# Layer 1 of a gated cross-attention and expert block: each quad's second norm gets its own chain, two experts' biases go in one 4-row product, SyncE loads weights first, and the engines' orders are placed anew

## The chip, the cores and the metric

The kernel runs on one core of a Trainium2 chip. The metric is the device time of one execution in microseconds (us). Five engines work from queues of their own and meet only at semaphores: TensorE (PE, with PEld for its weight loads), VectorE (DVE), ScalarE (ACT), GpSimd (POOL) and SyncE (SP), which here only issues transfers.

## The reference

The input `x` is 16 batches of 256 tokens with 128 features. Two layers follow each other, each an attention and an expert stage, both added to `x` through a gate. The change lies in the second layer (layer 1), which overlaps the end of layer 0:

```python
x = x + tanh(g_ffn[0])   * L0_ffn(layernorm(x))        # top 3 of 15 experts a token, and a shared one
x = x + tanh(g_xattn[1]) * L1_xattn(layernorm(x), ctx, ctx)   # 8 heads, 64 keys
x = x + tanh(g_ffn[1])   * L1_ffn(layernorm(x))

def L1_ffn(x):                         # k = 2 of 8 experts for a whole batch
    scores0 = x[:, 0, :] @ Wr + br     # the first token of a batch decides
    _, idx = top_k(scores0, 2)
    h = gelu(x @ W1[idx] + b1[idx])
    o = h @ W2[idx] + b2[idx]
    return sum(o over the 2 experts) / 2
```

## The kernel before, in words

A quad is four tiles of 128 tokens, so two batches; there are 8 quads (`NQ`), and 16 batches (`B`). The array `X` holds all tokens in SBUF. Layer 1 begins while the last outputs of layer 0's experts come in: POOL gathers them from `expert_rows` in 96 indirect transfers (L1900), 12 a quad, into two buffers; the gathers of quad n wait for `combine(n - 2)`.

For each quad the steps are these, with the engine and the line that a row shows. **Attention:** `combine` (DVE L2235, 12 instructions) adds the gathered rows; `first_norm` (DVE L269 and L273) takes mean and variance; `scales` (DVE L283 to L291, nine small instructions one after the other, each waiting for the last) works out the inverse root; `normalise` (ACT L308), `transpose_tokens` (PE L1923), `stage_tokens` (ACT L2094), `scores` (PE L1929 and L1932), `less_maximum` (DVE L2247, L2248), `exponentials` (ACT L2098), `probabilities` (DVE L2253 to L2256), `transpose_probabilities` (PE L1941), `stage_probabilities` (ACT L2103), `attention_output` (PE L1948), `add_attention` (DVE L2261). **Router:** `second_norm` (DVE), its chain of nine, `second_normalise` (ACT), `transpose_rows` (PE L1956), `high_half` (ACT L2112), `low_half` (DVE L2289), `router_scores` (PE L1962 to L1965), `choose` (DVE L2294 to L2296), which writes the experts of both batches to `idx1`.

**Experts, for each batch b:** SP waits for `choose`, and for each of two experts reads its number (L1888), issues the load of its weights (L1889, 129 KB) and of its bias row (L1891) on the same semaphore, `m_ld`; there are six buffers. `hidden(b)` (PE L1975 to L1977) waits for all four transfers; then `gelu` (ACT L2119), `hidden_high` (ACT L2126), `hidden_low` (DVE L2300), `outputs(b)` (PE: the biases L1987, the products L1991 to L1993), `add(b)` (DVE L2306) and a store (POOL L1907).

The order of the steps on each engine is written out by hand as a list of calls; an engine does nothing of a later call while an earlier one waits. For quads 2 to 6 the chain of `scales(n)` holds 8 columns: the first norm of quad n and the second norm of quad n - 2 together. `second_scales` exists for quads 5 to 7 alone. So the second norm of quads 0 to 4 waits for `scales` of the quad two further on.

Of the kernel before, what the change touches and what calls it, by code (L numbers as in the profile page):

```python
# [29 lines left out]
F16 = mybir.dt.float16  # L30
# [105 lines left out]
def build(nc, a, const, out):  # L136
    with ExitStack() as ctx:
# [1593 lines left out]
        with nc.Block() as block:  # L1731
# [85 lines left out]
            def _(act):  # L1817
# [26 lines left out]

        Yg = [AT[:, 1024 + NK * D * k:1024 + NK * D * (k + 1)].rearrange("p (c d) -> p c d", d=D) for k in range(2)]
        mh = [Gs[k][:, :, 0:HEADS] for k in range(2)]
        pTs = AT_s
        idx1 = sb("idx1", [TPB, NQ * K1], I32)

        diff = [tiles(AT[:, 256 * k:256 * k + 256]) for k in range(2)]  # L1850
        prob = [tiles(AT[:, 512 + 256 * k:768 + 256 * k]) for k in range(2)]
# [8 lines left out]
        bm16 = [spare[0:K1, 2048 + D * k:2048 + D * (k + 1)].bitcast(F16).rearrange("p (h d) -> p h d", h=2)  # L1860
                for k in range(MDEEP)]
        bias_one = spare[0:K1, 2048 + D * MDEEP:2048 + D * MDEEP + P // 2].bitcast(F16)

        with nc.Block() as block:
# [7 lines left out]
            m_ld = [sem(f"m1_weights_loaded{i}") for i in range(MDEEP)]  # L1872
            m_st, m_one = sem("m1_stored"), sem("m1_one")
            gat = [sem(f"a1_gathered{i}") for i in range(2)]
            T, A, O, TU, HB, YB = banks[0], banks[2], banks[3], banks[4], banks[5:7], banks[7]
            S, LG = banks[1][:, 0:TQ * L], TU[0:TPB, 0:E1]

            ALONE_FIRST = (0, 1, NQ - 1)

            @block.sync  # L1880
            def _(sp):
                sp.wait_ge(b2_kept, 16)
                for b in range(B):
                    n, k = b // TPB, b % TPB
                    after(sp, chosen, n)
                    after(sp, m_y, b - MDEEP)
                    for j in range(K1):
                        e = sp.value_load(idx1[k:k + 1, n * K1 + j:n * K1 + j + 1], min_val=0, max_val=E1 - 1)  # L1888
                        sp.dma_start(wm[b % MDEEP][:, j, :], ME[:, bass.ds(e, 1), :].rearrange("p o w -> p (o w)")  # L1889
                                     ).then_inc(m_ld[b % MDEEP], 16)  # L1890
                        sp.dma_start(bm16[b % MDEEP][j:j + 1, :, :].rearrange("p h d -> p (h d)"), bias_rows[bass.ds(e, 1), :]  # L1891
                                     ).then_inc(m_ld[b % MDEEP], 16)

            @block.gpsimd
            def _(pool):
                for n in range(NQ):
                    after(pool, combined, n - 2)
                    hold(pool, "pool")
                    for c in range(NK):
                        nc.gpsimd.indirect_dma_start(  # L1900
                            out=Yg[n % 2][:, c, :], out_offset=None, in_=expert_rows,
                            in_offset=bass.IndirectOffsetOnAxis(ap=places[:, n * NK + c:n * NK + c + 1], axis=0)
                        ).then_inc(gat[n % 2], 16)
                out_v = out.rearrange("b (t p) d -> p (b t) d", p=P)
                for b in range(B):
                    after(pool, m_x, b)
                    pool.dma_start(out_v[:, b * TPB:(b + 1) * TPB, :], xt(b)).then_inc(m_st, 16)  # L1907
                pool.wait_ge(m_st, 16 * B)

            @block.tensor  # L1910
            def _(pe):
# [7 lines left out]
                def transpose_tokens(n):  # L1919
                    after(pe, v_ready, n)  # L1920
                    after(pe, vT_ready, n - 1)
                    for j in range(TQ):
                        ins = nc.tensor.transpose(T[:, j * P:(j + 1) * P], ln_out[n % 2][:, j, :], ident)  # L1923
                    ins.then_inc(vT_psum, 1)

                def scores(n):
                    after(pe, vT_ready, n)
                    after(pe, less_max_ready, n - 1)
                    mm(S.rearrange("p (b t s) -> p b t s", b=2, t=TPB), sel16[:], keys_of(brow16, n), start=True, stop=False)  # L1929
                    for j in range(TQ):  # L1930
                        at = (n * 2 + j // TPB) * L
                        ins = mm(S[:, j * L:(j + 1) * L], xT_s[n % 2][:, j * P:(j + 1) * P], QK[:, at:at + L],  # L1932
                                 start=False, stop=(j == TQ - 1))
                    ins.then_inc(sc_psum, 1)

                def transpose_probabilities(n):
                    after(pe, prob_ready, n)
                    after(pe, pT_ready, n - 1)
                    hold(pe, "pe")
                    for j in range(TQ):  # L1940
                        ins = nc.tensor.transpose(A[0:L, j * P:(j + 1) * P], prob[n % 2][:, j, :], ident)  # L1941
                    ins.then_inc(pT_psum, 1)

                def attention_output(n):
                    after(pe, pT_ready, n)
                    after(pe, x_ready, n - 1)
                    for j in range(TQ):
                        ins = mm(O[:, j * D:(j + 1) * D], pTs[n % 2][:, j * P:(j + 1) * P], VO[:, n * 2 + j // TPB, :],  # L1948
                                 start=True, stop=True)
                    ins.then_inc(o_psum, 1)  # L1950

                def transpose_rows(n):
                    after(pe, ln2_ready, n)
                    after(pe, chosen, n - 1)
                    for j in range(TQ):
                        ins = nc.tensor.transpose(TU[:, j * P:(j + 1) * P], ln2[n % 2][:, j, :], ident)  # L1956
                    ins.then_inc(w_psum, 1)

                def router_scores(n):
                    after(pe, lo_ready, n)  # L1960
                    uh, ul = (uT[:, h, n * QTOK:(n + 1) * QTOK:SEQ] for h in range(2))
# [3 lines left out]
                    mm(LG, ones[0:1, 0:TPB], rows[0:1, 1, 0:E1], start=False, stop=True).then_inc(s_psum, 1)  # L1965
# [14 lines left out]
                def outputs(b):  # L1980
                    w, y = wm16[b % MDEEP], YB[:, 0:SEQ]
                    after(pe, m_lo, b)
                    after(pe, m_x, b - 1)
                    for t in range(TPB):
                        o = y[:, t * D:(t + 1) * D]
                        for h in range(2):
                            mm(o, bias_one, bm16[b % MDEEP][:, h, :], start=(h == 0), stop=False)  # L1987
                        for j in range(K1):
# [4 lines left out]
                            ins = mm(o, hl, wh, start=False, stop=(j == K1 - 1))  # L1993
# [8 lines left out]
                scores(1)  # L2002
                transpose_tokens(2)
                transpose_probabilities(1)
                scores(2)
                attention_output(1)
# [448 lines left out]
```

## Time and profile before

| | us |
|---|---|
| median of 3 runs | 551.49 |
| lowest and highest | 547.11, 553.48 |
| the profiled execution, its time | 550.5 |
| the profiled execution, its span | 548.7 |
| PE, DVE, ACT, POOL busy in it | 406.8, 375.7, 258.8, 274.3 |

The span is what the profile covers; 1.8 us of the execution lie around it. Every time of a row counts from the span's start. Layer 1's own work starts with the first `combine` at 367 us, so it holds the last third of the span. An engine's busy time there says less than the stretch in which it is busy, and what it waits for between.

### The profile page before, as it was taken

To read this page: it belongs to the slowest core of one execution; us is meant where nothing else is said; L and a number is where in the kernel's file an instruction comes from. 1 tells how busy PE (TensorE), PEld (TensorE's weight loads), DVE (VectorE), ACT (ScalarE), POOL (GpSimd) and SP (SyncE) were. 2 spreads that over 40 slices of the span, in tenths; PEclk is the share of its full clock that TensorE was granted. 3 is DMA by queue.
4 is the path that set the end of the run, shared out by engine and by line. 5 is a ranking of instruction groups with operands and counts; after the bars stand their busy time and mean duration, and the time that the engine had idled before them with its cause. 6 is when DMAs were issued, how large, how long until landed. Compare 5 with 4: busy or idle time off the path is not lost. (4 is left out here: it accounts for less than half of the span.)

```text
span 548.7 us, 10320 instructions
## 1 busy us (share of the span) xinstructions
PE 406.8 (74%) x2768; PEld 278.2 (51%) x2768; DVE 375.7 (68%) x1279; ACT 258.8 (47%) x559; POOL 274.3 (50%) x315
## 2 busy tenths in 40 slices
PE   1598899869884569989999999662434586479794
PEld 1274577645662223448877777221323364357462
DVE  2979588884788693747777776764558768768441
ACT  1689651630344332427776676322232466646441
POOL 3156401777736777503444444577777777401121
PEclk9859689686965586998999999895555556556565
DMA  7790000111101134127877685122111331211231
GB/s 216 223 246 6 1 11 6 58 49 58 49 29 40 53 107 139 38 47 141 175 168 169 167 164 143 51 53 53 52 52 51 92 92 51 85 49 58 79 98 48
DMA packets 68126, 47.55 MB, mean 87 GB/s; under 512 B 40091, under 2 KB 61707, under 8 KB 68075
## 3 DMA queue, kind: packets, MB, share of 16 engines
q1 hardware_dynamic: 55691, 22.93, 16.9%
q0 software_dynamic: 9952, 22.96, 14.9%
q10 hardware_dynamic: 2432, 1.05, 0.7%
q8 instruction: 24, 0.39, 0.3%
q14 instruction: 27, 0.22, 0.1%
HBM read 15.93 MB, written 18.62 MB: 63 GB/s over the span
## 5 line engine op out<-in xcount | busy, mean ns | idle before, releaser
L611 POOL DMA_INDIRECT sorted_rows<-hc,pos x96 | 96.0, 1000 | 67.5 <-DVEq L1102 39.4
L1900 POOL DMA_INDIRECT AT<-expert_rows,places x96 | 92.9, 967 | 32.2 <-issue 27.7
L1751 POOL DMA_DIRECT2D expert_rows<-AT x62 | 44.2, 714 | 73.7 <-ACT AT L1835 73.7
L1828 ACT ACTIVATE AT<-bank,WE 128x256 f32<-128x256 f32 x124 | 52.0, 470 | 31.4 <-PE bank L1772 30.4
L308 ACT ACTIVATE ln_out<-X,rs 128x128 f32<-128x128 f32 x64 | 26.3, 483 | 53.9 <-DVEq L2274 30.1
L1785 PE MATMUL bank<-WE,hcT 128*128 x248 | 50.7, 222 | 0.6 <-DVE hcT L1806 0.6
L1786 PE MATMUL bank<-WE,hcT 128*128 x248 | 48.9, 223 | 0.0
L1787 PE MATMUL bank<-WE,hcT 128*128 x248 | 47.9, 220 | 0.0
L1805 DVE TENSOR_SCALAR hcT<-AT 128x512 f16<-128x512 f32 x62 | 26.5, 427 | 27.2 <-ACT AT L1828 27.2
L1806 DVE SCALAR_TENSOR_TENSOR hcT<-AT,hcT 128x512 f16<-128x512 f32 x62 | 42.9, 692 | 2.1
L1907 POOL DMA_DIRECT2D out<-X x16 | 11.5, 724 | 61.0 <-DVE X L2306 56.7
L269 DVE BATCH_NORM_STATS2 stats<-X 128x6 f32<-128x128 f32 x128 | 27.9, 279 | 15.3 <-DMA X<-in_x 10.3
L2235 DVE SCALAR_TENSOR_TENSOR X<-AT,gk,X 128x128 f32<-128x128 f32 x96 | 27.4, 347 | 11.3 <-DMA AT<-expert_rows,places 10.6
L479 ACT ACTIVATE MT<-bank,cols 128x512 f32<-128x512 f32 x24 | 16.4, 687 | 29.4 <-PE bank L445 23.7
L1923 PE MATMUL bank<-cst,ln_out 128*128 128x128 f32 x32 | 8.8, 432 | 25.2 <-ACT ln_out L308 25.2
L1785 PEld LDWEIGHTS bank<-WE,hcT 128*128 128x128 f16 x248 | 24.2, 97 | 5.9 <-issue 1.6
L1786 PEld LDWEIGHTS bank<-WE,hcT 128*128 128x128 f16 x248 | 24.1, 97 | 4.2 <-issue 0.4
L2119 ACT ACTIVATE WE<-bank,hcT 128x256 f32<-128x256 f32 x32 | 13.4, 468 | 24.6 <-PE bank L1977 24.6
L1787 PEld LDWEIGHTS bank<-WE,hcT 128*128 128x128 f16 x248 | 24.4, 98 | 0.0
L1835 ACT COPY AT<-bank 128x256 f32<-128x256 f32 x62 | 23.1, 372 | 1.8 <-PE bank L1787 1.8
L1941 PE MATMUL bank<-cst,AT 128*64 128x128 f32 x32 | 7.7, 388 | 21.3 <-DVE AT L2256 21.2
L243 POOL TENSOR_TENSOR WE<-raw,WE 128x512 f16<-128x512 f32 x15 | 17.6, 1175 | 11.3 <-ACT WE L239 11.2
(316 smaller groups left out, 1195.5 us busy)
## 6 DMA issues: line engine op xcount, KB each, us to landing
expert_rows<-AT POOLq DMA_DIRECT2D x62, 128.0 KB, 2.9
hcT<-ME SPq DMA_DIRECT2D x32, 129.0 KB
out<-X POOLq DMA_DIRECT2D x16, 128.0 KB, 2.2
sorted_rows<-zeros SPq DMA_DIRECT2D x15, 128.0 KB
sorted_rows<-hc,pos POOLq DMA_INDIRECT x96, 2.2
AT<-expert_rows,places POOLq DMA_INDIRECT x96, 2.5
WE<-in_L_ffn_rW SPq DMA_DIRECT2D x1, 1024.0 KB, 9.3
WE<-in_L_ffn_rW SPq DMA_DIRECT2D x2, 512.0 KB, 8.4
```

Source lines behind the costliest of these rows:

```text
L269: ins = nc.vector.bn_stats(stats[:, j, :], x[:, j, :])
L308: ins = nc.scalar.activation(dst[:, j, :], x[:, j, :], ACT.Identity, bias=rs[par][:, 4, second * TQ + j:second * TQ + j + 1], scale=rs[par ...
L611: nc.gpsimd.indirect_dma_start(out=sorted_rows, out_offset=bass.IndirectOffsetOnAxis(ap=pos[:, n * NK + c:n * NK + c + 1], axis=0), in_=u1 ...
L1751: pool.dma_start(expert_rows[bass.ds(b * BLK, BLK), :].rearrange("(t q) d -> q t d", q=P), ys[k]).then_inc(x_st[k], 16)
L1785: mm(o, hh, wh, start=(c == 0), stop=False)
L1786: mm(o, hh, wl, start=False, stop=False)
L1787: ins = mm(o, hl, wh, start=False, stop=(c == 1))
L1805: lnk(nc.vector.tensor_scalar(hs[par][:, 0, :], hf[par], SH, None, ALU.mult))
L1806: nc.vector.scalar_tensor_tensor(hs[par][:, 1, :], hf[par], SH, hs[par][:, 0, :], ALU.mult, ALU.subtract).then_inc(x_lo, 1)
L1828: ins = nc.scalar.activation(hf[par][:, s], HB[par][:, s], ACT.Gelu, bias=bias[c], scale=UN1)
L1900: nc.gpsimd.indirect_dma_start(out=Yg[n % 2][:, c, :], out_offset=None, in_=expert_rows, in_offset=bass.IndirectOffsetOnAxis(ap=places[:, ...
L2235: ins = nc.vector.scalar_tensor_tensor(X[:, n * TQ + j, :], Yg[n % 2][:, c, :], gk[:, n * NK + c:n * NK + c + 1], X[:, n * TQ + j, :], ALU ...
```

## The change

All of it is in layer 1.

1. The chain over 8 columns is gone. `scales(u)` holds the first norm alone, and `second_scales(u)` is called for every quad (now called a unit, with the same four tiles). There are 16 chains in place of 11.
2. The bias of an expert, a high and a low half, lies in two rows of 128 in place of one row of 256, so two experts' biases are four rows. One product with a 4-row weight and a moving operand of 256 columns (the 128 columns read twice) sets both tiles of a batch, in place of four 2-row products of 128 columns. It stands ahead of the wait for `hidden_low`.
3. SP reads both experts' numbers of a batch in one load and issues the weights of both batches of a quad before the four bias transfers. The biases have semaphores of their own, `m_bl`, for which only `outputs` waits.
4. The lists of calls on PE, ACT and DVE are written in another order.

```diff
-        bm16 = [spare[0:K1, 2048 + D * k:2048 + D * (k + 1)].bitcast(F16).rearrange("p (h d) -> p h d", h=2)
-                for k in range(MDEEP)]
-        bias_one = spare[0:K1, 2048 + D * MDEEP:2048 + D * MDEEP + P // 2].bitcast(F16)
+        bm16 = [spare[0:2 * K1, 2048 + D // 2 * k:2048 + D // 2 * (k + 1)].bitcast(F16) for k in range(MDEEP)]
+        bias_one = spare[0:2 * K1, 2048 + D // 2 * MDEEP:2048 + D // 2 * MDEEP + P // 2].bitcast(F16)
...
-                for b in range(B):
-                    n, k = b // TPB, b % TPB
-                    after(sp, chosen, n)
-                    after(sp, m_y, b - MDEEP)
-                    for j in range(K1):
-                        e = sp.value_load(idx1[k:k + 1, n * K1 + j:n * K1 + j + 1], min_val=0, max_val=E1 - 1)
-                        sp.dma_start(wm[b % MDEEP][:, j, :], ME[:, bass.ds(e, 1), :].rearrange("p o w -> p (o w)")
-                                     ).then_inc(m_ld[b % MDEEP], 16)
-                        sp.dma_start(bm16[b % MDEEP][j:j + 1, :, :].rearrange("p h d -> p (h d)"), bias_rows[bass.ds(e, 1), :]
-                                     ).then_inc(m_ld[b % MDEEP], 16)
+                for u in range(NU):
+                    after(sp, chosen, u)
+                    chosen_experts = {}
+                    for k, b in enumerate(batches(u)):
+                        at = idx1[k:k + 1, u * K1:(u + 1) * K1]
+                        experts = nc.values_load_multi_w_load_instructions(
+                            at, engines=[mybir.EngineType.SP], min_val=0, max_val=E1 - 1,
+                            skip_runtime_bounds_check_because="the index of a column of the scores")[1]
+                        after(sp, m_y, b - MDEEP)
+                        for j, e in enumerate(experts):
+                            sp.dma_start(wm[b % MDEEP][:, j, :], ME[:, bass.ds(e, 1), :].rearrange("p o w -> p (o w)")
+                                         ).then_inc(m_ld[b % MDEEP], 16)
+                        chosen_experts[b] = experts
+                    for b in batches(u):
+                        for j, e in enumerate(chosen_experts[b]):
+                            sp.dma_start(bm16[b % MDEEP][2 * j:2 * j + 2, :],
+                                         bias_rows[bass.ds(e, 1), :].rearrange("o (h d) -> (o h) d", h=2)
+                                         ).then_inc(m_bl[b % MDEEP], 16)
...
                 def hidden(b):
                     w = wm16[b % MDEEP]
-                    pe.wait_ge(m_ld[b % MDEEP], (b // MDEEP + 1) * 16 * 2 * K1)
                     after(pe, m_hf, b - 2)
+                    after(pe, lo_ready, unit_of[b])
+                    pe.wait_ge(m_ld[b % MDEEP], (b // MDEEP + 1) * 16 * K1)
...
                 def outputs(b):
                     w, y = wm16[b % MDEEP], YB[:, 0:SEQ]
+                    after(pe, m_x, b - 1)
+                    pe.wait_ge(m_bl[b % MDEEP], (b // MDEEP + 1) * 16 * K1)
+                    mm(y.rearrange("p (t d) -> p t d", t=TPB), bias_one,
+                       bm16[b % MDEEP].rearrange("p (o d) -> p o d", o=1).broadcast_to([2 * K1, TPB, D]), start=True, stop=False)
                     after(pe, m_lo, b)
-                    after(pe, m_x, b - 1)
                     for t in range(TPB):
                         o = y[:, t * D:(t + 1) * D]
-                        for h in range(2):
-                            mm(o, bias_one, bm16[b % MDEEP][:, h, :], start=(h == 0), stop=False)
                         for j in range(K1):
                             hh, hl = (hs[b % 2][:, h, j * SEQ + t * P:j * SEQ + (t + 1) * P] for h in range(2))
                             wh, wl = (w[:, j, (2 + h) * D:(3 + h) * D] for h in range(2))
                             mm(o, hh, wh, start=False, stop=False)
                             mm(o, hh, wl, start=False, stop=False)
-                            ins = mm(o, hl, wh, start=False, stop=(j == K1 - 1))
+                            ins = mm(o, hl, wh, start=False, stop=(t == TPB - 1 and j == K1 - 1))
                     ins.then_inc(m_y, 1)
...
+                def second_scales(u):
+                    after(dve, ln2_ready, u - 2)
+                    unit_roots(u, TQ).then_inc(second_done, 1)
...
-                def scales(n):
-                    after(dve, v_ready, n - 2)
-                    norms = 1 if n in ALONE_FIRST else 2
-                    if norms == 2:
-                        after(dve, ln2_ready, n - 4)
-                    link(chain_of(n % 2, slice(0, norms * TQ)))
-                    dve.sem_inc(first_done, 1)
-                    if norms == 2:
-                        dve.sem_inc(second_done, 1)
...
                 scales(1)
                 add_attention(0)
                 second_norm(0)
+                second_scales(0)
+                less_maximum(1)
                 combine(2)
                 first_norm(2)
                 scales(2)
-                less_maximum(1)
                 probabilities(1)
+                low_half(0)
+                choose(0)
+                add_attention(1)
+                second_norm(1)
+                second_scales(1)
                 combine(3)
+                first_norm(3)
+                scales(3)
+                low_half(1)
                 less_maximum(2)
-                add_attention(1)
-                first_norm(3)
+                hidden_low(0)
+                hidden_low(1)
+                choose(1)
                 probabilities(2)
-                second_norm(1)
-                scales(3)
-                low_half(0)
+                add(0)
+                combine(4)
+                less_maximum(3)
+                first_norm(4)
+                scales(4)
                 add_attention(2)
...
```

Queues of SP. The two pieces show the first quad of layer 1's experts, before and in the change; `hcT<-ME` is a load of weights, `WE<-bias_rows` one of a bias, and an ISA row is arithmetic on an address or number. The second piece begins behind the first load of numbers (L1904).

```order
L1888 TENSOR_LOAD idx
L1888 ISA x2
L1889 ISA
L1889 DMA hcT<-ME 128x258
L1891 ISA
L1891 DMA WE<-bias_rows 1x256
L1888 TENSOR_LOAD idx
L1888 ISA x2
L1889 ISA
L1889 DMA hcT<-ME 128x258
L1891 ISA
L1891 DMA WE<-bias_rows 1x256
```

```order
L1909 ISA
L1909 DMA hcT<-ME 128x258
L1909 ISA
L1909 DMA hcT<-ME 128x258
L1904 TENSOR_LOAD idx
L1909 ISA
L1909 DMA hcT<-ME 128x258
L1909 ISA
L1909 DMA hcT<-ME 128x258
L1914 ISA
L1914 DMA WE<-bias_rows 2x128
```

Before, the piece is one batch, and a second like it follows; now two batches' weights stand ahead of the first of four bias transfers.

On DVE, behind `add_attention(0)` (L2261 before, L2342 now), the first quads read as follows, before and in the change.

```order
L2261 SCALAR_TENSOR_TENSOR X<-bank,tg,X 128x512
L269 BN_STATS stats<-X 128x6 x4
L273 BN_AGGR mv<-stats 128x2 x4
L2235 SCALAR_TENSOR_TENSOR X<-AT,gk,X 128x128 x12
L269 BN_STATS stats<-X 128x6 x4
L273 BN_AGGR mv<-stats 128x2 x4
L283 TENSOR_SCALAR rs<-mv 128x8
L286 TENSOR_SCALAR rs<-rs 128x8
```

```order
L2342 SCALAR_TENSOR_TENSOR X<-bank,tg,X 128x512
L2307 BN_STATS stats<-X 128x6 x4
L2311 BN_AGGR mv<-stats 128x2 x4
L283 TENSOR_SCALAR rs<-mv 128x4
L286 TENSOR_SCALAR rs<-rs 128x4
L288 SCALAR_TENSOR_TENSOR rs<-rs 128x4
L289 TENSOR_TENSOR rs<-rs 128x4
L290 SCALAR_TENSOR_TENSOR rs<-rs 128x4
L288 SCALAR_TENSOR_TENSOR rs<-rs 128x4
L289 TENSOR_TENSOR rs<-rs 128x4
L290 SCALAR_TENSOR_TENSOR rs<-rs 128x4
L291 SCALAR_TENSOR_TENSOR rs<-mv,rs 128x4
```

The chain of quad 0's second norm moved from behind `combine(2)` (L2235) to the place right behind its statistics.

On PE, around `transpose_probabilities(5)` (L1941 before, L1988 now): before, it stands ahead of `hidden(4)` (L1975); now `scores(6)` and `hidden(5)` stand ahead of it, and `hidden(4)` ahead of those.

```order
L1956 MATMUL bank<-cst,KmT 128x128 x4
L1923 MATMUL bank<-cst,ln_out 128x128 x4
L1941 MATMUL bank<-cst,AT 64x128 x4
L1975 MATMUL bank<-uT,hcT 128x256
```

```order
L1976 MATMUL bank<-brow,sel 128x256
L1979 MATMUL bank<-QK,xT_s 128x64 x4
L2025 MATMUL bank<-uT,hcT 128x256
L2026 MATMUL bank<-uT,hcT 128x256
L2027 MATMUL bank<-uT,hcT 128x256
L2025 MATMUL bank<-uT,hcT 128x256
L2026 MATMUL bank<-uT,hcT 128x256
L2027 MATMUL bank<-uT,hcT 128x256
L1988 MATMUL bank<-cst,AT 64x128 x4
```

What moved is one batch's hidden product and one quad's scores to ahead of the point at which quad 5's probabilities are transposed; `router_scores(3)` and `outputs(3)` moved there too, by the lists.

## Rows read from the trace of the kernel before

**Rows 1.** The page, busy times and costliest groups.

```profile
PE 406.8 (74%) x2768; PEld 278.2 (51%) x2768; DVE 375.7 (68%) x1279; ACT 258.8 (47%) x559; POOL 274.3 (50%) x315
...
L1900 POOL DMA_INDIRECT AT<-expert_rows,places x96 | 92.9, 967 | 32.2 <-issue 27.7
```

**Rows 2.** Windows: length, busy time (instructions) of PE, PEld, DVE, ACT, POOL, clock.

```profile
367.00:476.28 109.28, 52.47 (x249) 38.26 (x249) 74.34 (x302) 44.71 (x89) 82.21 (x86) 0.54 0.24 66
476.28:526.82 50.54, 42.46 (x269) 30.00 (x269) 33.91 (x133) 27.25 (x55) 4.27 (x6) 0.57 0.20 65
526.82:548.70 21.88, 13.33 (x110) 8.32 (x108) 5.50 (x10) 5.03 (x10) 4.98 (x7) 0.66 0.22 70
...
502.60:508.20 5.60, 5.01 (x49) 3.57 (x47) 4.59 (x19) 4.73 (x12) 0.72 (x1) 1.00 0.27 89
```

**Rows 3.** Timeline of POOL: start, us, instruction; the last gather.

```profile
471.00 0.95 POOL L1900 DMA_INDIRECT AT<-expert_rows,places  x1 [0.30 <-issue]
```

**Rows 4.** Chain of waits, at a quad's last gather: start, us, what.

```profile
394.75 2.51 DMA AT<-expert_rows,places
```

**Rows 5.** Timeline of DVE: combines, a chain of 8 columns, `choose` of quads 0, 7.

```profile
402.56 0.17 DVE L283 TENSOR_SCALAR rs<-mv 128x8 f32<-128x8 f32 x1
...
427.32 0.16 DVE L2296 CAST idx<-i 2x2 int32<-2x2 uint32 x1
...
476.28 3.48 DVE L2235 SCALAR_TENSOR_TENSOR X<-AT,gk,X 128x128 f32<-128x128 f32 x12
...
526.66 0.16 DVE L2296 CAST idx<-i 2x2 int32<-2x2 uint32 x1
```

**Rows 6.** Timeline of DVE: a chain's first and last; from `less_maximum(5)` to `choose(2)`.

```profile
372.17 0.17 DVE L283 TENSOR_SCALAR rs<-mv 128x4 f32<-128x4 f32 x1
373.77 0.16 DVE L291 SCALAR_TENSOR_TENSOR rs<-mv,rs 128x4 f32<-128x4 f32 x1
...
470.39 0.42 DVE L2247 TENSOR_REDUCE Gs<-bank 128x32 f32<-128x256 f32 x1 [0.24 <-DVE rs L291]
471.64 0.28 DVE L2296 CAST idx<-i 2x2 int32<-2x2 uint32 x1
```

**Rows 7.** Timeline of PE: hidden, scores, attention output, router, outputs, hidden.

```profile
477.11 0.40 PE L1975 MATMUL bank<-uT,hcT 128*128 128x256 f16 x1 [0.82 <-DMA WE<-bias_rows]
...
478.50 0.39 PE L1929 MATMUL bank<-brow,sel 33*128 33x256 f16 x1
...
480.72 2.07 PE L1948 MATMUL bank<-VO,MT 64*128 64x128 f32 x8
482.72 0.17 PE L1962 MATMUL bank<-wr,uT 128*2 128x8 f16 x1
...
483.00 0.39 PE L1987 MATMUL bank<-WE 2*128 2x128 f16 x2
483.32 0.29 PE L1991 MATMUL bank<-hcT,WE 128*128 128x128 f16 x1
...
485.00 0.42 PE L1975 MATMUL bank<-uT,hcT 128*128 128x256 f16 x1
```

**Rows 8.** Chain of waits: SP's first number for quad 2, its last bias transfer.

```profile
471.96 0.45 SPq L1888
...
535.02 1.45 DMA WE<-bias_rows
```

**Rows 9.** Timeline of SP's queue: quad 2's first weights and bias, last weights.

```profile
472.80 0.49 SPq L1889 DMA_DIRECT2D hcT<-ME  x1
473.49 0.32 SPq L1891 DMA_DIRECT2D WE<-bias_rows  x1
...
478.94 0.49 SPq L1889 DMA_DIRECT2D hcT<-ME  x1
```

**Rows 10.** Timeline of PE, end: `hidden(15)` and `outputs(15)`.

```profile
536.52 0.36 PE L1975 MATMUL bank<-uT,hcT 128*128 128x256 f16 x1 [1.45 <-DMA WE<-bias_rows]
...
540.76 0.37 PE L1987 MATMUL bank<-WE 2*128 2x128 f16 x2 [0.67 <-DVE X L2306]
```

More of the change, by code:

```diff
@@ new lines, in scores @@
+                def scores(u):
+                    after(pe, less_max_ready, u - 1)
+                    after(pe, vT_ready, u)
+                    nb, b0, w = len(batches(u)), batches(u)[0], width(u)
+                    keys = brow16[:, b0 * L:(b0 + nb) * L].rearrange("p (b o s) -> p b o s", b=nb, o=1).broadcast_to(
+                        [L_ROWS, nb, TPB, L])
+                    mm(S[:, 0:w * L].rearrange("p (b t s) -> p b t s", b=nb, t=TPB), sel16[:], keys, start=True, stop=False)
+                    for j in range(w):
+                        at = (b0 + j // TPB) * L
+                        ins = mm(S[:, j * L:(j + 1) * L], xT_s[u % 2][:, j * P:(j + 1) * P], QK[:, at:at + L],
+                                 start=False, stop=(j == w - 1))
@@ new lines, in transpose_rows, with router_scores @@
+                def transpose_rows(u):
+                    after(pe, chosen, u - 1)
+                    after(pe, ln2_ready, u)
+                    for j in range(width(u)):
+                        ins = nc.tensor.transpose(TU[:, j * P:(j + 1) * P], ln2[u % 2][:, j, :], ident)
+                    ins.then_inc(w_psum, 1)
+                def router_scores(u):
+                    after(pe, lo_ready, u)
+                    nb, at = len(batches(u)), UNITS[u][0] * P
+                    LG = TU[0:nb, 0:E1]
+                    uh, ul = (uT[:, h, at:at + width(u) * P:SEQ] for h in range(2))
@@ new lines, in low_half, with choose @@
+                def low_half(u):
+                    at, w = UNITS[u][0] * P, width(u) * P
+                    hi, lo = (uT[:, h, at:at + w] for h in range(2))
+                    after(dve, hi_ready, u)
+                    nc.vector.scalar_tensor_tensor(lo, TU[:, 0:w], SU, hi, ALU.mult, ALU.subtract).then_inc(lo_ready, 1)
+                def choose(u):
+                    nb = len(batches(u))
+                    v, i = v8[u % 2][0:nb, 0, :], i8[u % 2][0:nb, 0, :]
+                    after(dve, s_psum, u)
+                    link(nc.vector.max(v, TU[0:nb, 0:E1]))
+                    link(nc.vector.max_index(i, v, TU[0:nb, 0:E1]))
+                    nc.vector.tensor_copy(idx1[0:nb, u * K1:(u + 1) * K1], i[:, 0:K1]).then_inc(chosen, 1)
@@ L2349, in _ @@
+                low_half(2)
                 probabilities(4)
[L2350 to L2356 removed]
+                add(2)
+                less_maximum(5)
                 combine(6)
                 first_norm(6)
+                choose(2)
                 scales(6)
[L2360 to L2361 removed]
@@ L2381, in _ @@
+                add(5)
+                hidden_low(7)
                 add_attention(6)
                 second_norm(6)
+                low_half(5)
+                probabilities(7)
+                add(6)
+                choose(5)
                 second_scales(6)
-                add(4)
-                low_half(5)
-                hidden_low(6)
+                hidden_low(8)
+                add(7)
                 add_attention(7)
                 second_norm(7)
-                choose(5)
```

472 lines of the change are left out of this document (240 added, 232 removed).

## The prediction, as it went on record

> **What bounds the kernel now.** The page's busy times [rows 1] name no engine: PE is busy 74% of the whole span, and layer 1 is only its last third. So I read the windows next, cut at the two events that divide layer 1: the start of the last `combine`, and the end of the last `choose` [rows 2, 5].
>
> *First stretch, 367.0 to 476.3 us.* POOL's gathers set the pace. All 96 are issued 0.967 + 0.30 us apart without a pause [rows 1], the last at 471.00 [rows 3], and one lands 2.51 us after its start [rows 4]. So the last quad's rows are there at 473.5, and no order of the other engines can bring `combine(7)` ahead of that. It starts at 476.28, 2.8 us later. PE is busy 52.5 of 109.3 us here and DVE 74.3 [rows 2]; both have room.
>
> *Second stretch, 476.3 to 526.8 us.* POOL has nothing to gather. PE is busy 42.5 of 50.5 us at a mean granted clock of 0.57 [rows 2], which is mostly the lower of its two levels, 1.2 GHz (0.50), with a piece at 2.4 GHz (1.00) [rows 2]. DVE is busy 33.9. PE bounds this stretch: it works off experts of batches whose quads were attended to long before. What stands in this stretch that could have been done in the first is the kernel's loss.
>
> *Why it stands there.* Quad 0's experts are chosen at 427.5 [rows 5], some 60 us after its first `combine`. The second norm waits for the chain of the quad two further on [the eight-column chain at 402.56, rows 5], and `low_half` and `choose` stand behind further quads' attention. Experts 4 and 5, of quad 2, are chosen at 471.9 [rows 6], and `hidden(4)` runs only at 477.11 [rows 7].
>
> *End, 526.8 to 548.7 us.* SP takes a number, a weight load and a bias load, four times one after the other; `hidden(15)` starts when the last bias has landed, having waited 1.45 us [rows 8, 10], and 12.2 us later the span is over.
>
> **The change, part by part.**
>
> *Separate chains.* A chain of nine takes from 372.17 to 373.93, 1.8 us, and 2.0 with its link to the next step [rows 6]. 16 chains in place of 11 add 5 x 2.0 = 10 us to DVE, all of it in the first stretch (quads 5 to 7 had their own already). With `less_maximum(6)` and one more `choose`, which also move ahead of `combine(7)`, about 0.9 and 0.7 us (both steps stand in the 1.5 us from 470.39 to 471.92, [rows 6]), DVE's work before `combine(7)` grows by 11.6 us, against 109.3 - 74.3 = 35 us without a busy DVE. What hides it is the wait for gathers. If all of it lay on the path, `combine(7)` would come 11.6 later; if none of it, it could come up to 2.8 earlier. I followed the new list over the last quads with the durations of these rows: `combine(6)` is bound to its gathers (last landing 12 x 1.26 = 15.1 us before the last, at 458.4), and 16.1 us of DVE work stand between its start and `combine(7)`: combine 3.6, norm 1.5, `choose` 0.7, chain 2.0, and then, by the same steps' lengths elsewhere in the trace, about 8.3 for an attention add, `low_half`, a norm, a chain, a `choose`, the probabilities and a maximum. So 474.6: **-1.7**, near the gathers' limit.
>
> *New order.* By the lists, `hidden(4)`, `hidden(5)`, `scores(6)`, `router_scores(3)` and `outputs(3)` leave PE's second stretch for the first, `hidden(12)` leaves it for the end, and `outputs(10)` enters it. From the rows of the timeline [rows 7]: a hidden product takes 1.39 us (477.11 to 478.50), scores 2.22 (to 480.72), router scores 0.28, outputs 2.00 (483.00 to 485.00). So 3 x 1.39 + 2.22 + 0.28 + 2.00 = 8.7 leaves, and 1.7 enters: -7.0. Those moved to the first stretch, 7.3 us, run there in PE's 57 idle us. If the stretch is set by quad 7's own sequence rather than by PE's work, this gives nothing; if the idle 8.1 us shrink as well, it can give more, down to DVE's own work there: 33.9 less the 1.6 moved out, so 32.3 in place of 50.5, which is -18.
>
> *Biases in one product.* A pair of the 2-row products takes 0.32 us (483.00 to 483.32, [rows 7]), 0.65 for a batch. The trace has no 4-row product of 256 columns; its nearest row is the keys' product of 33 rows and the same columns, which issues the next after 0.32 at the low clock. A hidden product of that width goes at 1.39 / 6 = 0.23. I take 0.31: -0.34 a batch, bounds 0 (if it takes as long as the four) and -0.65 (hidden in the wait for `hidden_low`). Six batches (4 to 9) in the second stretch: **-2.0**, making its sum **-9.0**. What hides the four products elsewhere needs no price.
>
> *SP.* The last weights of quad 2 are issued 478.94 - 471.96 = 6.98 us after its first number [rows 8, 9]. Now two loads of numbers and four of weights precede it: 0.84 to the first weights (471.96 to 472.80) and 0.69 to whatever is issued next (473.49), [rows 8, 9], so about 2.1 a batch and 3.6 at the fourth weights: 3.4 earlier. The biases follow in about 4 x 0.45 (0.32 of issue each, [rows 9], and an address) and land 1.45 later, some 7.5 us after the first number; `outputs(14)` stands behind `hidden(15)`, later than that, so they delay nothing. At the end PE then has, ahead of `hidden(15)` and without a wait, hidden products 12 to 14 and outputs 11 to 13; 3 x 1.39 + 3 x 1.66 = 9.2 us after `router_scores(7)`, whose end is some 0.7 ahead of that of `choose(7)`, 526.1, where it takes 10.4 now (to 536.52, [rows 10]). So -1.2, and -0.7 for the last two batches' biases (both are on the path: `outputs(15)` waits for `add(14)`, [rows 10]): **-1.9**, bounds 0 and -4.1.
>
> *Reordered waits on a semaphore* of one engine cost nothing: each call waits for the same events as before, and what is queued behind them is the call itself.
>
> *Sum:* -1.7 - 9.0 - 1.9 = -12.6. The profiled execution took 550.5, so 537.9; the median of the runs is 1.0 above it, so 538.9, and I say **539**.
>
> **The clock.** The piece at 2.4 GHz, 502.6 to 508.2, did 5.0 us of PE work [rows 2]; at 1.2 GHz it would take some 5 us more. The rest of the stretch, though 80% busy and more, stayed at the low level. Were the piece lost, the sum would be -7.6; were all of it at the high level, PE would no longer bound. I take it as unchanged, since about as dense a stretch remains. The Trainium skill (TensorE: Matmul & The Clock Gate, Part 1: The HAM clock gate) says that a gate grants the array half its pulses after it has idled and all of them after it has been kept busy. That rule speaks against a change that takes products out of a stretch, and would make it -7.6; the row of 42.5 busy us at 0.57 shows that being busy most of the time did not suffice here, so there is little to lose.
>
> **Rivals.**
>
> 1. *Quad 7's own sequence sets the second stretch.* From `combine(7)` to `choose(7)` 22 steps on three engines follow each other, and work taken out beside them becomes idle PE. Or the fast piece goes. For it: PE idles 8 us there already. Against it: 84% busy. The first gives -1.7 - 2.0 - 1.9 = -5.6, so 545.9; the second -7.6, 543.9. Some of both: 543 to 549. Chance 0.22.
> 2. *DVE becomes the bound of the first stretch, and the kernel is slower.* The five extra chains and what is moved up stand on DVE ahead of `combine(7)`; DVE does nothing of a later call while an earlier waits, and the new list interleaves more quads. It decides from the point at which more than 14 of the 35 free us can't be used: then 11.6 comes whole before `combine(7)`. The second stretch, set by quad 7, gives only its biases, 2.0, and the end 1.9: +11.6 - 2.0 - 1.9 = +7.7, so 559. Against it: the gathers leave DVE waiting at each `combine`. Chance 0.09.
> 3. *More than the sum.* The waits in the second stretch shrink with the work, or more of it is granted 2.4 GHz: down to DVE's 32.3 us, it would be -18.2 in place of -9.0, so 530. Chance 0.06.
> 4. *The earlier experts only queue.* `hidden(4)` and `hidden(5)` wait on `choose(2)`, which is now behind `combine(6)`; were they late by 3 us, PE's order would hold up `scores(6)` behind them, and half of the moved 7.3 us is lost: 543. It is within my case's own range.
>
> **The numbers.** My own case has 0.63, with 533 to 544. The range 533 to 550 takes in rival 1 and leaves out rivals 2 and 3, with an edge of the first on each side. A change of 1% (5.5 us) is about what a measurement of this kernel can tell from none. Faster by over 1% is under 546: my case, rival 3 and a third of rival 1, 0.76. Within 1%: the rest of rival 1 and a bit of rival 2, 0.15. Slower: 0.09.
>
> **What the profile after would show.** The last gather is still issued near 471, and the last `combine` starts at 474 to 476; at 480 or later, DVE is the bound and rival 2 holds. `choose(0)` ends near 409 in place of 427.5, `choose(2)` near 465. `choose(7)` ends near 516 (474.6 + 50.5 - 9.0); at 520 or later rival 1 holds. PE busy in that stretch falls from 42.5 to about 33. The wait of `hidden(15)` is gone, and SP's fourth weights come 3.6 us after its first number. The prediction is wrong if PE's idle time in the second stretch grows by as much as its work shrinks.

## The result, and the profile after

The changed kernel takes 529.28 us (median of 4 runs, 527.93 to 530.42); the kernel before, run beside it, 549.64 (4 runs). The ratio is 0.9623, with a 95% interval of 0.9554 to 0.9692: 20 us less. That is 10 us under the 539 that was forecast, and 4 us under the lower end of the range, 533. About 2 of the 10 are not the sum's: the forecast started from 551.5 for the kernel before, which took 549.6 beside the changed one. The profiled execution took 527.93 us, with a span of 526.1. A few executions lie over 1.5% above the fastest of their kernel; all ratios below are of the others, the medians of all.

Cut at the same events as [rows 2], the windows of the changed kernel read so (length, busy time and instructions of PE, PEld, DVE, ACT and POOL, then the granted clock):

```profile
365.18:471.32 106.14, 57.76 (x275) 43.24 (x276) 82.58 (x352) 44.32 (x89) 81.15 (x86) 0.53 0.25 69
471.32:508.66 37.34, 27.89 (x219) 21.50 (x217) 32.38 (x127) 27.29 (x54) 4.91 (x8) 0.82 0.25 81
508.66:526.10 17.44, 9.17 (x86) 6.29 (x84) 4.83 (x9) 5.87 (x12) 4.70 (x7) 0.79 0.29 92
```

| piece of the span | before | after | difference | forecast |
|---|---|---|---|---|
| to the first `combine` | 367.0 | 365.2 | -1.8 | 0 |
| first stretch, to the last `combine` | 109.3 | 106.1 | -3.1 | -1.7 |
| second stretch, to the last `choose` | 50.5 | 37.3 | -13.2 | -9.0 |
| end | 21.9 | 17.4 | -4.4 | -1.9 |

The first row is no work of the change: over the kernels run here the first `combine` starts anywhere between 365.2 and 371.4. The second stretch is where most came from. It holds 27.9 us of PE work in place of 42.5, at a granted clock of 0.82 in place of 0.57, and DVE is busy in 32.4 of its 37.3 us, so DVE is the engine to suspect as the bound now; two experiments below test it.

What each engine waits for in that stretch says the same (who waited for whom: us in total, times, longest); the first fence is of the kernel before, the second of the changed one.

```profile
DVE X L2306 <- PE bank L1993: 6.9, 3, 3.8
DVE Gs L2253 <- ACT AT L2098: 3.8, 1, 3.8
PE bank L1975 <- DMA WE<-bias_rows: 3.4, 3, 2.0
```

```profile
PE bank L1967 <- ACT ln_out L2140: 4.5, 1, 4.5
PE bank L2011 <- DVE uT L2357: 3.1, 3, 1.7
DVE WE L2369 <- ACT WE L2188: 1.4, 3, 0.6
DVE X L2342 <- PE bank L1995: 0.6, 1, 0.6
```

Before, DVE waited 6.9 us for the outputs (L1993) and 3.8 for the exponentials, and PE 3.4 for bias transfers. After, DVE's largest sums of waits are 1.4 and 0.6 us, and it is PE that waits, for what stands behind DVE.

The marks by which the prediction was to be read, on DVE's timeline of the changed kernel (the `choose` of quads 0, 2 and 7 by its cast, and the last `combine`), and the last gather on POOL's:

```profile
406.53 0.16 DVE L2365 CAST idx<-i 2x2 int32<-2x2 uint32 x1
...
461.97 0.16 DVE L2365 CAST idx<-i 2x2 int32<-2x2 uint32 x1
...
471.32 3.49 DVE L2299 SCALAR_TENSOR_TENSOR X<-AT,gk,X 128x128 f32<-128x128 f32 x12
...
508.50 0.16 DVE L2365 CAST idx<-i 2x2 int32<-2x2 uint32 x1
```

```profile
468.49 0.95 POOL L1926 DMA_INDIRECT AT<-expert_rows,places  x1 [0.30 <-issue]
```

If the last gather takes the 2.51 us of [rows 4], it lands at 468.49 + 2.51 = 471.0, and the last `combine` starts 0.3 us later, where it was 2.8 us late before [rows 3 to 5]. Its row shows no wait, though: from 461.97 on the timeline shows no wait of DVE, which comes to `combine(7)` just as the gathers are in, so both end there together. Five more chains, a maximum and a `choose`, 8.2 us of busy DVE more, cost this stretch nothing.

On SP's queue, the last quad's loads:

```profile
505.24 3.00 SPq L1909 DMA_DIRECT2D hcT<-ME  x4
508.43 1.60 SPq L1914 DMA_DIRECT2D WE<-bias_rows  x4
511.14 2.99 SPq L1909 DMA_DIRECT2D hcT<-ME  x4
514.32 1.59 SPq L1914 DMA_DIRECT2D WE<-bias_rows  x4
```

Four weights take 3.0 us from the first issue, four biases 1.6. But quad 7, chosen at 508.66, gets its first weights only at 511.14, because quad 6, chosen 4.2 us before it, is still being served. The chain of waits that ended last shows the same: it leaves DVE at `choose(6)`, not at `choose(7)`, and runs through SyncE's queue up to `hidden(14)`.

```profile
504.28 0.17 DVE idx L2365
504.46 0.64 SPq L1904
...
511.14 0.50 SPq L1909
511.79 1.98 DMA hcT<-ME
...
513.91 0.27 PE bank L2025
```

### The profile page after: what moved, and what is told of

The parts are those of the page before. It is cut to its first block and busy times, and to the rows that moved or that the text cites. A ratio compares the mean times of both kernels' runs of the same rounds, so it can differ in the third digit from the quotient of the medians.

```text
span 526.1 us, 10165 instructions
## 1 busy us (share of the span) xinstructions
PE 389.0 (74%) x2720; PEld 270.8 (51%) x2720; DVE 383.5 (73%) x1324; ACT 259.4 (49%) x559; POOL 272.4 (52%) x315
## 5 line engine op out<-in xcount | busy, mean ns | idle before, releaser
L1785 PE MATMUL bank<-WE,hcT 128*128 x248 | 50.6, 222 | 0.6 <-DVE hcT L1806 0.6
L1967 PE MATMUL bank<-cst,ln_out 128*128 128x128 f32 x32 | 8.0, 397 | 23.6 <-ACT ln_out L2140 23.6
L308 ACT ACTIVATE ln_out<-X,rs 128x128 f32<-128x128 f32 x32 | 13.2, 482 | 23.6 <-DVE rs L291 23.6
L269 DVE BATCH_NORM_STATS2 stats<-X 128x6 f32<-128x128 f32 x64 | 14.0, 279 | 13.9 <-DMA X<-in_x 11.2
L243 POOL TENSOR_TENSOR WE<-raw,WE 128x512 f16<-128x512 f32 x15 | 17.4, 1158 | 11.4 <-ACT WE L239 11.3
L443 PE MATMUL bank<-uT,S 128*128 128x512 f16 (+1 forms) x32 | 14.8, 463 | 11.2 <-DVE tab L1636 5.2
L2140 ACT ACTIVATE ln_out<-X,rs 128x128 f32<-128x128 f32 x32 | 13.2, 482 | 20.0 <-DVE rs L291 19.9
```

Of the source, the lines that this page charges most:

```text
L1785: mm(o, hh, wh, start=(c == 0), stop=False)
L2140: ins = nc.scalar.activation(dst[:, j, :], xu(u)[:, j, :], ACT.Identity, bias=rs[u % 2][:, 4, at:at + 1], scale=rs[u % 2][:, 1, at:at + 1])
```

## The experiments

Each was compared with the kernel before on the same chip. There are several chips, on which the kernel before has medians of 549.5 (e1 to e4), 552.2 (f1 to f4) and 551.3 (g1 to g4), so kernels are to be compared by their ratios and not by their medians. The lengths of the three stretches are those of the profiled execution: first, second, end. The last column, layer 1, is their sum. It leaves out what lies ahead of the first `combine`, which no edit touches and which differs by up to 6.2 us between the profiled executions.

| kernel | median us | ratio, 95% interval | first | second (clock) | end (clock) | layer 1 |
|---|---|---|---|---|---|---|
| before | 549.6 | | 109.3 | 50.5 (0.57) | 21.9 (0.66) | 181.7 |
| the change | 529.3 | 0.9623 (0.9554 to 0.9692) | 106.1 | 37.3 (0.82) | 17.4 (0.79) | 160.9 |
| e1, old lists | 539.4 | 0.9828 (0.9746 to 0.9909) | 107.5 | 45.9 (0.64) | 16.8 (0.93) | 170.2 |
| e2, old biases | 536.0 | 0.9764 (0.9686 to 0.9843) | 106.3 | 39.2 (0.69) | 17.4 (0.86) | 162.8 |
| e3, old SyncE | 542.2 | 0.9873 (0.9796 to 0.9949) | 106.3 | 39.9 (0.69) | 23.9 (0.75) | 170.1 |
| e4, lists and chains alone | 543.7 | 0.9869 (0.9775 to 0.9964) | 107.4 | 41.7 (0.66) | 23.8 (0.50) | 172.9 |
| f1, SyncE and biases alone | 537.8 | 0.9778 (0.9713 to 0.9843) | 106.7 | 45.0 (0.66) | 16.9 (0.88) | 168.6 |
| f2, chains doubled | 536.1 | 0.9709 (0.9661 to 0.9757) | 106.1 | 42.7 (0.70) | 17.1 (0.90) | 166.0 |
| f3, before, filler on PE | 550.3 | 0.9983 (0.9952 to 1.0013) | 109.0 | 50.6 (0.64) | 23.2 (0.50) | 182.7 |
| f4, the change, filler on PE | 530.4 | 0.9605 (0.9558 to 0.9651) | 106.0 | 37.1 (0.87) | 17.9 (0.79) | 161.0 |
| g1, SyncE alone | 543.8 | 0.9823 (0.9743 to 0.9904) | 107.2 | 46.6 (0.57) | 21.5 (0.66) | 175.3 |
| g2, biases alone | 548.6 | 0.9949 (0.9912 to 0.9986) | 109.2 | 48.2 (0.68) | 21.0 (0.74) | 178.4 |
| g3, short chains | 529.9 | 0.9620 (0.9561 to 0.9680) | 106.7 | 34.3 (0.92) | 20.0 (0.72) | 161.0 |
| g4, GpSimd loads the last batch | 532.4 | 0.9666 (0.9588 to 0.9744) | 106.1 | 37.6 (0.68) | 17.8 (0.79) | 161.4 |

**Parts undone in the changed kernel.** e1 puts back the old lists of calls; the second chain is a call of its own in the old place.

```diff
                 scales(2)
+                second_scales(0)
                 less_maximum(1)
```

> The change with the old lists of calls on PE, ACT and DVE; the second chain is separate but stands right behind scales(n) two quads further on, where the joint chain stood. Biases in one product and SyncE's weights first stay. Theory A (the lists are the gain: they take 7 us of PE work out of the second stretch and leave DVE as its bound): 540 to 546, choose(0) near 427 again, second stretch 46 us or more at a clock under 0.65. Theory B (biases and SyncE's order are the larger part): under 537. Rival C (the separate chains themselves cost on DVE): over 549.

It kept 1.7% of the 3.8%. Lists and the place of the chains are worth some 2%, 11 us (9.3 by layer 1), and the second stretch is where: 45.9 us in place of 37.3, `choose(0)` at 428 again. Theory A's time and stretch came within 0.6 us of their lower ends (539.4 for 540, 45.9 for 46), but its reading, that the lists are nearly all, did not hold: nearly half of the gain was still there.

e2 puts back the four bias products of a batch, behind the wait for `hidden_low`.

```diff
-                    mm(y.rearrange("p (t d) -> p t d", t=TPB), bias_one,
-                       bm16[b % MDEEP].rearrange("p (o d) -> p o d", o=1).broadcast_to([2 * K1, TPB, D]), start=True, stop=False)
...
+                        for h in range(2):
+                            mm(o, bias_one, bm16[b % MDEEP][:, h, :], start=(h == 0), stop=False)
```

> The change with the four 2-row products a batch in the place and layout of before; all else as in the change. If PE bounded the second stretch, 9 batches from there to the end cost 0.34 us or more each: +3 us or more, 532 to 534. Theory A (DVE bounds the second stretch, PE has room): +0.5 to +2 us, only at the last batches, 529.5 to 531.

The two measures disagree. The ratio puts the product at 1.4% of the time in this company, over the 534 and the 531 at which the two expectations end, but its interval touches that of the change. The profiled execution (530.9 us), the fastest of the four, shows 1.9 us in layer 1, which is theory A's 0.5 to 2. The size stays open between the two.

e3 puts back SyncE's old order and the wait of `hidden` for all four transfers.

```diff
-                        experts = nc.values_load_multi_w_load_instructions(
...
+                        e = sp.value_load(idx1[k:k + 1, n * K1 + j:n * K1 + j + 1], min_val=0, max_val=E1 - 1)
+                        sp.dma_start(wm[b % MDEEP][:, j, :], ME[:, bass.ds(e, 1), :].rearrange("p o w -> p (o w)")
+                                     ).then_inc(m_ld[b % MDEEP], 16)
+                        sp.dma_start(bm16[b % MDEEP][2 * j:2 * j + 2, :],
...
                     pe.wait_ge(m_ld[b % MDEEP], (b // MDEEP + 1) * 16 * K1)
+                    pe.wait_ge(m_bl[b % MDEEP], (b // MDEEP + 1) * 16 * K1)
```

> The change with SyncE reading one number at a time and a bias transfer behind each weight load, hidden waiting for all four; the biases' product stays. SyncE's fourth weights come 3.4 us later. Theory A: the last quad is on the path with its loads, so +2 to +5 us, 531 to 534. If SyncE's order is a large part through earlier experts everywhere: +6 or more.

It was 2.5% over the change, some 14 us: by its ratio the largest single part. By layer 1 it is 9.2 us, as much as e1's 9.3; 4.0 us more lie ahead of the first `combine`, where the edit changes nothing. Its hidden products wait 14.9 us for bias transfers and 4.1 for weights, those of the change 1.7 in all. With the new lists the end is 23.9 us long. Its timeline of PE shows the last hidden products, batches 12 to 15, each waiting for SyncE (in brackets the wait and what ended it):

```profile
516.23 0.27 PE L2019 MATMUL bank<-uT,hcT 128*128 128x256 f16 x1 [1.51 <-DMA hcT<-ME]
520.79 0.37 PE L2019 MATMUL bank<-uT,hcT 128*128 128x256 f16 x1 [2.14 <-DMA hcT<-ME]
524.94 0.27 PE L2019 MATMUL bank<-uT,hcT 128*128 128x256 f16 x1 [1.00 <-DMA WE<-bias_rows]
528.93 0.27 PE L2019 MATMUL bank<-uT,hcT 128*128 128x256 f16 x1 [2.18 <-DMA WE<-bias_rows]
```

They start 4.0 to 4.6 us apart, which is SyncE's pace for two experts (some 1.95 us each) and not PE's. The new lists bring the last two choices to within 4.2 us of each other, and at that pace a quad takes SyncE 7.8 us.

e4 undoes both.

> Both undone together: only the separate chains and the new lists are left of the change. Theory A: the sum of the two single costs, 532 to 537, so still two thirds or more of the gain of 20. Theory B: 540 or more.

Its ratio equals that of e3, so with the new lists and without SyncE's new order no gain of the one bias product can be told; that PE waits for SyncE either way would explain it. Separate chains and lists alone are worth 1.3% (0.4 to 2.3), a third of the gain, not two thirds. Theory A's sum of the single costs fell, and theory B's 540 or more came: the parts need each other.

**Parts alone on the kernel before.** f1 takes SyncE's order and the biases together, g1 SyncE's alone, g2 the bias product alone; chains and lists are the old ones.

> The kernel before with SyncE's new order and the biases in one product; chains and lists as before. Against the run with old lists (539.4) it lacks only the separate chains. If those cost DVE time that is on the path: under 538. If a separate chain in the old place costs nothing, being hidden by the gathers: 539 to 541, a gain of 10 from SyncE and biases alone. The prediction's price of the two was 3.9, so 545.

> The kernel before with SyncE's new order alone: numbers read in one load, weights of a quad ahead of its biases, hidden waiting for the weights alone. The biases stay four products. If SyncE's order is the larger part of the 12 us that the two give: 541 to 544. If its 13 us in the changed kernel come only from the new lists, which bring the last two choices 4 us apart: 548 or more.

> The kernel before with the biases in one product ahead of the wait for hidden_low, SyncE as before. By the prediction 9 batches at 0.34 us from the last combine to the end: 3 us less, 548. If it only becomes waiting for SyncE, as in the pair e3 and e4: within 1 us of the kernel before.

The two together give 2.2%, 12 us, where the prediction had 3.9. g1 gives 1.8% of it (1.0 to 2.6) and g2 0.5% (0.1 to 0.9): by the ratios they add up on the old lists. By layer 1 g1 gives 6.4 us. SyncE's order acts in the second stretch, 46.6 us in place of 50.5, and in the first, 107.2 in place of 109.3, and hardly at the end. The waits of the hidden products for a load or a bias over layer 1, before and in g1, are these:

```profile
PE bank L1975 <- DMA WE<-bias_rows: 9.1, 6, 2.2
```

```profile
PE bank L1989 <- DMA hcT<-ME: 1.1, 2, 0.6
```

Eight of the 9.1 us are gone. In g2, where SyncE is the old one, they rise to 13.1: part of what the one product saves is only waited for. Between e1 and f1 lie, of the engines' work, only the separate chains in their old place; the intervals overlap, so what five chains cost by themselves is under what these runs can tell.

**What bounds the second stretch.** f2 works out the second chains of quads 5 to 7 twice; g3 leaves three of the nine instructions out of every chain of layer 1.

```diff
+                    if u >= 5:
+                        link(unit_roots(u, TQ))
                     unit_roots(u, TQ).then_inc(second_done, 1)
```

> The change with the second chains of quads 5, 6 and 7 worked out twice: 3 x 2.0 = 6 us more work for DVE between the last combine and the last choose, none elsewhere. Theory A (DVE bounds the second stretch): the stretch grows by 5 to 6 us, 534 to 536. Theory D (it is quad 7's own sequence that sets it): only the chain of quad 7 and what it delays counts, +2 to +3. Theory E (PE bounds it): 0 to +1.

> The change with one refinement step in place of two in each of layer 1's 16 chains, which leaves three of nine instructions out (the norms are less exact): 0.6 us less DVE work a chain, 2.4 us in the second stretch. If DVE sets that stretch: it falls by 2 to 2.4 us, with 0.6 to 1 more ahead of it at most, 526 to 527.5. If not: no change, 529.

For some 6 us of DVE work more the second stretch grows by 5.4 us (37.3 to 42.7), which leaves theories D (2 to 3) and E (0 to 1) out; the time grows by 0.9%, 5 us. For 2.4 us less it shrinks by 3.1 (to 34.3), 0.7 more than was taken out. So DVE's work sets its length, from both sides. In g3 the time as a whole stayed (529.9), and 2.5 us were given back in the end, 20.0 in place of 17.4 us. Its timeline of PE shows `hidden(14)` waiting for its weights:

```profile
513.87 0.37 PE L2025 MATMUL bank<-uT,hcT 128*128 128x256 f16 x1 [1.88 <-DMA hcT<-ME]
```

In the change it waits 0.86. Counted from `choose(7)`, `hidden(14)` starts 5.84 us later here and 5.25 in the change, as its weights land 0.6 later (2.56 us in place of 1.98, from an issue at the same distance). From `hidden(14)` to `hidden(15)` it then takes 2.95 us in place of 1.89, for the same products, since that piece is granted 0.50 in g3 and 1.00 in the change:

```profile
513.87:516.82 2.95, 2.95 (x20) 2.06 (x20) 0.00 (x0) 1.44 (x3) 0.00 (x0) 0.50 0.31 97
```

```profile
513.91:515.80 1.89, 1.84 (x19) 1.28 (x20) 0.80 (x2) 1.01 (x3) 0.72 (x1) 1.00 0.42 140
```

These two are 1.7 of the 2.5 us. At the end, then, PE's clock is on the path. Whether the granted clock there is lower in every execution of g3, one profile of each doesn't say.

**The clock.** f3 and f4 add products whose results nothing reads where PE waits, 24 behind `scores(5)` in the kernel before, 36 ahead of `transpose_tokens(7)` in the changed one.

```diff
+                    for _ in range(n):
+                        mm(T[:, 0:SEQ], ident16[:], uT[:, 0, 0:SEQ], start=True, stop=True)
```

> The kernel before with 24 extra products of 256 columns (5.1 us at 1.2 GHz, results unused) on PE behind scores(5), where it waits 5.8 us for the choice of quad 2. Theory F (what PE did just before decides the clock of the second stretch, and the clock is a part of the gain): the granted clock of the second stretch rises from 0.57 to over 0.7 and the time falls by 2 to 6 us, 543 to 547. If the clock isn't moved by it: 549 to 551.

> The change with 36 extra products of 256 columns (3.9 us at 2.4 GHz, results unused) on PE between hidden(7) and transpose_tokens(7), where it waits 4.5 us. Theory F: the clock stays at 1.00 through 480 to 500 and the second stretch falls by 1 to 2 us if PE is still on the path there, by nothing if DVE alone sets it; 527 to 529.5. If the products make PE late: 531.

Both raised the mean granted clock of the second stretch, from 0.57 to 0.64 and from 0.82 to 0.87, and neither moved the time. In f4 that is what a stretch bound by DVE should do. In f3 PE's busy time fell from 42.5 to 40.4 us and the stretch stayed at 50.6: PE only waited longer, so PE's own work was not all of what bounded the kernel before either. For the changed kernel the profile of g4, described below, says more. Its second stretch has the same 219 products, was granted 0.68 and is as long:

```profile
474.12:511.73 37.61, 31.95 (x219) 24.09 (x218) 32.60 (x127) 27.60 (x55) 5.52 (x8) 0.68 0.26 84
```

PE is busy 32.0 us there in place of 27.9, in 37.6 in place of 37.3 us. So the clock of 0.82 is no condition of the short stretch. What a clock above 0.64 would be worth in the kernel before stays open.

**One more version.** g4 lets GpSimd read the numbers of batch 15 and load its weights and biases, behind `store(9)`.

```diff
+                    after(pool, chosen, u)
+                    at = idx1[k:k + 1, u * K1:(u + 1) * K1]
+                    experts = nc.values_load_multi_w_load_instructions(
+                        at, engines=[mybir.EngineType.Pool], min_val=0, max_val=E1 - 1,
...
                 store(9)
+                load_last(B - 1)
```

> The change with GpSimd reading the numbers and loading the weights and biases of batch 15, behind store(9), so that SyncE has seven loads fewer ahead of the end. SyncE issues batch 15's second weights 9 us after it begins quad 6, the last choice being 4.2 us after the one before. Theory: SyncE's queue sets the start of hidden(15); with GpSimd it can start 1 to 2.5 us earlier, the time falls by 1 to 2 us, 527.5. If GpSimd's slower loads land late: 530 or more.

No gain: layer 1 takes 161.4 us in place of 160.9. `hidden(14)`, still SyncE's, starts 5.2 to 5.3 us behind the last `choose` in both kernels, and `hidden(15)` stands behind it and `outputs(13)` in PE's list, 1.9 us later in both: batch 15's own loads were not what it waited for. No version here beats the change.

## Why the prediction was right or wrong

**Gathers as the limit of the first stretch: held.** `combine(7)` came 0.3 us behind its gathers; the stretch shrank by 3.1 us, the forecast being 1.7 with a bound of 2.8. The work put on DVE (11.6 us forecast, 8.2 by its busy time) was hidden, as costed, and rival 2, the slower one, did not come: DVE idled 23.6 us there. But DVE came to `combine(7)` without a wait, so no room was left at that point. That this gain belongs to chains and lists was too narrow: SyncE's order alone brings 2.1 us of it (g1). Rival 4 did not come either: `hidden(4)` and `hidden(5)` waited for no load.

**SyncE's order: the step that failed.** The prediction priced it for the last quad only, as -1.2 of the -1.9 at the end, and put it at nothing in the second stretch, without a reason. Alone it is worth 1.8% by the ratio, some 10 us, and 6.4 in layer 1 (g1), of which 3.9 in the second stretch; in the changed kernel some 14 us by the ratio and 9.2 in layer 1 (e3). Two things were missed. The trace of before had the 9.1 us in six waits of `hidden` for bias transfers, shown above, of which 3.4 lie in the second stretch and 1.45 at the end; two of them stand in the prediction's rows (0.82, [rows 7], and 1.45, [rows 10]), and only the last entered its sum. In layer 1 the chain of waits that ended last in the kernel before goes through a bias transfer of SyncE four times, three of them ahead of the end:

```profile
435.16 1.45 DMA WE<-bias_rows
...
475.73 1.33 DMA WE<-bias_rows
...
516.60 1.36 DMA WE<-bias_rows
...
535.02 1.45 DMA WE<-bias_rows
```

And the prediction took SyncE's time as a latency from one choice on, not as the pace of a queue: once the lists bring two choices to 4.2 us from each other, the old order's 7.8 us a quad is the bound of the end. The length itself was right: 3.6 us to the fourth weights were expected, and the timeline gives 511.14 + 2.99 - 0.49 less the load's start at 510.08, so 3.6.

**Second stretch: right in kind, too small.** The moved PE work was priced at -7.0. Lists and chains together are worth 7 us alone (e4) and 9 to 11 beside the rest (the change against e1), of which 8.6 in this stretch. It went to 37.3 us, not 41.5, and SyncE's order accounts for 2.6 of the 4.2 between them (e3). That PE bounded this stretch before was too strong: in f3 its work fell by 2.1 us and nothing moved. Now DVE's work bounds it. The prediction had that work as 32.3 us; the row has 32.4, and the stretch is 5 us longer than that. It was the floor of rival 3, "more than the sum", which got a chance of 0.06 and is the case that came. That its figure, 530, is also the time measured is in part luck: it had 18.2 us from this stretch, which gave 13.2, while the end gave 2.5 more than forecast and the piece ahead of the first `combine` 1.8. The prediction's own case added three terms as if each left the others' waits in place.

**One bias product: size right, worth dependent on its company.** At the low level it takes 0.32 us where 0.31 was expected, against 0.65 for the four; in the changed kernel's timeline of PE:

```profile
422.20 0.39 PE L2034 MATMUL bank<-WE 4*128 4x256 f16 x1
422.52 0.29 PE L2042 MATMUL bank<-hcT,WE 128*128 128x128 f16 x1
```

The prediction's terms for it make 2.7 us. Alone, on the old lists, it gave 0.5% (0.1 to 0.9), so 3; beside SyncE's order and the new lists 1.4% by the ratio and 1.9 us by layer 1; with the new lists and without SyncE's order nothing that can be told. A price by durations holds on the old lists; with other parts changed it depends on who waits.

**The clock: taken as unchanged, and it rose.** It went from 0.57 to 0.82. The Trainium skill (TensorE: Matmul & The Clock Gate, Part 1: The HAM clock gate) says that the gate is set by how busy the array has been recently, which the prediction read as speaking against taking products out. The fast piece was not lost here but grew. These rows neither bear the rule out nor go against it. Products last longer at the lower level (0.42 us for one of `hidden` in place of 0.27), so a low clock itself raises the busy share (84% at 0.57, 75% at 0.82); by count the changed stretch has 5.9 products a us (219 in 37.3 us) and the old one 5.3 (269 in 50.5). By f3 and f4 a somewhat higher clock is worth nothing measurable, and by g4 the short stretch does not need the 0.82.

**Marks.** `choose(0)` at 406.7 (409 expected), `choose(2)` at 462.1 (465), `combine(7)` at 471.3 (474 to 476): each came 2 to 3 us early, 1.8 of it because layer 1 began earlier. The wait of `hidden(15)` is gone, as forecast, but one of 0.86 us stands before `hidden(14)`. `choose(7)` came at 508.7, not 516. PE's idle time in the second stretch did not grow by what its work shrank (8.1 to 9.4 us, against 14.6 less work), which was the condition named for being wrong on the slow side; the miss lay on the fast one.

## What to carry to other kernels

Sum up, for the engine that a stretch is to be charged to, each of its waits, say in which stretch each stands, and for each whether the change ends it: the view of who waited for whom had the 9.1 us in one row. Then look whether the chain that ended last goes through them. A queue that issues loads for one choice after another has a pace, and when a change brings the choices closer, that pace is the next bound, whatever its latency was. When several parts shorten one stretch, work out the next engine's busy time in it first: if that lies far below the length that the sum leaves, the gain can go further than the sum, towards that time.

## What the runs showed of the hardware

On SyncE a read of a number, the issue of a load of 129 KB and that of a bias transfer take about 1.95 us an expert in turn (in e3 weights are issued at 522.72, 524.69 and 526.65); with both numbers of a batch in one read and the loads first, four loads are issued in 3.0 us and four biases in 1.6. A product of 4 rows and 256 columns, two times the same 128, takes 0.32 us at 1.2 GHz, as does one of 33 rows. PE's busy time says little without the granted clock beside it: the same 219 products of the second stretch kept PE busy 27.9 us at 0.82 and 32.0 at 0.68 (g4), in a stretch of the same length.
